# Two graph layers on eight cores: the opening, the boundary between two batches and the closing are rearranged

## The chip, the cores and the metric

The kernel runs on the 8 cores of one Trainium2 chip, each of which works on 2 of the 16 batches and shares nothing with the others. The metric is the device time of the slowest core in microseconds (us). The engines of a core are TensorE (PE in the profile), VectorE (DVE), ScalarE (ACT), GpSimd (POOL) and SyncE (SP), which here issues DMAs only. The program is written as one instruction stream for each engine, with semaphores between them, so the order on an engine is the order of the text.

## The reference, cut to what matters

```python
def _L0_gnn_ref(hidden, adj, a0, a1, a2, a3, bias):
    h = hidden
    def e_of(a):
        return _leaky(jnp.einsum('bid,bjd->bij', h * a[:, 0], h))
    alpha = jnp.where(adj == 1, e_of(a0), neg_inf)
...
    alpha = jax.nn.sigmoid(alpha)
    return jnp.einsum('bij,bjd->bid', alpha, h) + bias

def _L1_gnn_ref(X, A, W, a_src, a_dst):
    Wh = (X @ W).reshape(B, N, H, F)
    e_src = jnp.einsum('bnhf,hf->bnh', Wh, a_src)
    e_dst = jnp.einsum('bjhf,hf->bjh', Wh, a_dst)
    e = jax.nn.leaky_relu(e_src[:, :, None, :] + e_dst[:, None, :, :], LRELU_ALPHA)
    alpha = jax.nn.softmax(jnp.where((A > 0)[..., None], e, NEG_INF), axis=2)
    Hout = jax.nn.elu(jnp.einsum('bijh,bjhf->bihf', alpha, Wh))
    return Hout.reshape(B, N, H * F)

x = _layernorm(x + _L0_gnn_ref(x, adj, ...))
x = _layernorm(x + _L1_gnn_ref(x, adj, ...))
```

x is 16 x 1024 x 256 in float32; adj, 16 x 1024 x 1024 in int32, is symmetric and holds 0 and 1, so of layer 0's four kinds only the first occurs; with H = 4 heads of F = 64.

## The kernel before, in words

A batch's 1024 rows are 8 tiles of 128 rows (t = 0 to 7). It goes through three stages, and `over_batches` weaves the next batch's first steps (`prepare`) into the last stage of a batch, and the last steps of a batch (`finish`) into the first stage of the next.

**Score stage (layer 0).** The scores are symmetric, so for tile t TensorE computes only the columns from t on (`score`, L972). ScalarE squashes them with two Tanh (`squash`, L638, L639), VectorE takes their maximum (`leak`, L1231; in batch 0 it adds 1 as well, L1234), ScalarE writes the float16 high part (`high_alpha`, L652; in batch 1 it also adds 1, L653), GpSimd the low part (`split_alpha`, L510, L506), VectorE masks both with the adjacency (`mask_own`, L1243), TensorE turns the blocks right of the diagonal (`turn`, L991), VectorE masks the turned ones (`mask_turned`, L1298), and TensorE adds up the tile's output in 24 matmuls (`add_up`, L1012). VectorE adds x and takes the statistics (`take_sum`, L1308 to L1314), GpSimd the root's inverse (`scale_rows`, L518), VectorE normalises (L1320). The adjacency becomes a 0/1 mask by one comparison a tile: by VectorE for tiles 0 to 3 (`build_edge`, L1208) and by ScalarE for 4 to 7 (`late_edge`, L665). In batch 0 each tile's adjacency comes as a near half (columns 0 to 511) and a far half; VectorE and ScalarE take the near ones as said, ScalarE all far halves (`far_edge`, L669). In batch 0, ahead of the x1 stage, `square_norms` (TensorE) and `extend_weights` (VectorE, L1188 to L1197) prepare the second layer's weights.

**x1 stage.** TensorE turns the normalised rows (`turn_x1`, L1026), ScalarE writes their high part (`x1_part`, L759), VectorE the low part (L1326), and TensorE multiplies by W (`value`, L1039).

**Step stage (layer 1).** 4 heads x 8 tiles are 32 steps. ScalarE makes a tile's 128x1024 factors (`lift`, L815), VectorE masks them (`make_step`, L1422), and TensorE multiplies them by the values (L1123, L1127). In a head's first steps the sums of the head before are taken from PSUM (`take_head`, L1476, L1479, after step 4) and the softmax sums inverted (`invert`, L1548, L1550, after step 5; L1557 multiplies by them for the last two heads of the closing batch).

**Boundary.** While batch 0's last steps run, batch 1's first scores are made. Batch 0's output is finished inside batch 1's score stage: GpSimd divides (`divide`, L573), ScalarE takes Exp and Relu over 2048 columns (`finish`, L866, L869), GpSimd adds quarters (L584), VectorE adds and takes statistics (L1578, L1584, L1586), and ScalarE and VectorE normalise (L873, L1581).

**Checks.** The kernel checks its inputs' ranges and falls back to a general path by a flag. For batch 1 ScalarE does this with `check_adj` (L716, 7 in the score stage's second half and after it, one later) and `check_x` (L705).

**Closing.** For the last batch, heads 0 and 1 are divided by GpSimd. Heads 2 and 3 are inverted and multiplied by VectorE, squashed by ScalarE (`grow_closing`, L797) and added by VectorE (`finish_closing`, L1605, L1608; `add_closing`, L1599). Statistics of columns 0 to 127 (L1538) come ahead of the last `take_head`, those of 128 to 255 (L1619) after it; L1622 combines them. GpSimd takes variance plus eps and the power (`scale_closing`, L563, L565), half by half; VectorE makes the shift (L1631) and normalises tiles 0, 1, 4, 5 (L1634), ScalarE 2, 3, 6, 7 (`normalise_closing`, L859); SyncE stores four pieces of 256 KB (`store_closing`, L441).

## Time and profile before

| what | value |
|---|---|
| median of 3 runs | 242.42 us (242.31 to 242.49) |
| profiled execution, its own time | 242.2 us |
| its span on the slowest core (core 3) | 240.4 us |
| spans of cores 0 to 3 (one die) | 240.2, 240.2, 240.2, 240.4 us |
| spans of cores 4 to 7 (the other) | 239.3, 239.7, 239.1, 239.2 us |
| granted TensorE clock, die medians | 0.961 and 0.966 |
| busy: TensorE / VectorE / ScalarE / GpSimd | 85% / 82% / 77% / 26% |

The execution's own time is its span and 1.8 us around it. The profile page holds busy shares, the span in 40 slices, the chain of waits that ended last, and the costliest groups of instructions. The trace's timeline gives each row the start, the duration, engine, line, operation, buffers (written<-read), shape, count, and in brackets the idle time before it with what ended it; a row "xN" sums N instructions back to back. L numbers are lines of the kernel before, unless they stand in the change.

The stages on core 3 are: opening to about 25 us, batch 0's score stage to 56, x1 and steps to 121, batch 1's score stage to 158, x1 and steps to 223, closing to 234, then the last stores.

### The profile page before, as it was taken

What the parts mean: (1) busy time and instruction counts of PE and PEld (TensorE: products, weight loads), DVE (VectorE), ACT (ScalarE), POOL (GpSimd) and SP (SyncE); (2) the same over time, 40 slices, a digit from 0 to 9 for tenths busy, and PEclk for the clock granted to TensorE, in tenths of its full rate; (3) what the DMA queues carried; (4) which work ended last, traced back from release to release, by engine and by line L of the source; (5) the groups of instructions that cost most, each with busy time, mean ns of one, the idle gap of its engine ahead of it and who ended that gap; (6) DMA issues with size and microseconds to landing.
All of it is one profiled execution on the core that took longest, in us unless ns stands there. A gap on an engine that the chain in (4) does not pass through costs nothing.

```text
span 240.4 us, 7307 instructions; the slowest of 8 cores (239.1 to 240.4 us)
## 1 busy us (share of the span) xinstructions
PE 204.1 (85%) x3006; PEld 177.7 (74%) x3006; DVE 197.9 (82%) x457; ACT 184.0 (77%) x280; POOL 62.0 (26%) x90
## 2 busy tenths in 40 slices
PE   8696989998989899979979869997999999799000
PEld 8253779996659799979857649886789999799000
DVE  1896689978699999999977599986599999989870
ACT  2779999795569998958899975977589999791130
POOL 2323356474000000000073785634000022220040
PEclk9997999999999999999999979999999999999855
DMA  6999204103992000003000000010200000000023
GB/s 141 297 305 315 85 1 131 47 4 97 329 292 74 3 3 3 3 3 90 5 0 3 0 0 3 0 61 30 87 5 1 3 3 5 0 4 5 0 77 106
DMA packets 7522, 15.76 MB, mean 66 GB/s; under 512 B 795, under 2 KB 3132, under 8 KB 7228
## 3 DMA queue, kind: packets, MB, share of 16 engines
q1 hardware_dynamic: 7340, 15.24, 20.5%
q8 instruction: 25, 0.41, 0.7%
q14 instruction: 13, 0.11, 0.2%
q10 hardware_dynamic: 144, 0.00, 0.0%
HBM read 13.15 MB, written 2.10 MB: 63 GB/s over the span
## 4 chain that ended last, share of the span: by engine, by line
PE 35%; DVE 18%; ACT 17%; issue 12%; DVEq 7%; ACTq 3%; DMA 3%; POOL 2%; POOLq 1%; SPq 0%
PE ps L1012 13%; PE ps L1123 9%; ACT alpha L815 6%; PE ps L1039 3%; DVE weights L1422 3%; PE ps L1127 3%; DMA x_cols<-in_xT_halves 3%; PE ps L972 2%; DVEq L1521 2%; ACT ps L639 1%; ACT alpha L638 1%; ACT edge L665 1%; PE ps L1026 1%; DVE alpha L1231 1%; ACTq L718 1%
## 5 line engine op out<-in xcount | busy, mean ns | idle before, releaser
L1123 PE MATMUL ps<-step_rhs,weights 128*128 128x130 f16 x1024 | 82.6, 219 | 3.8 <-DVE weights L1422 3.6
L1123 PEld LDWEIGHTS ps<-step_rhs,weights 128*128 128x128 f16 x1024 | 63.6, 97 | 5.0 <-DVE weights L1422 2.4
L815 ACT ACTIVATE alpha<-weights,dst_steep 128x1024 bf16<-128x1024 f32 x58 | 62.7, 1138 | 5.9 <-DVE weights L1422 5.1
L1127 PE MATMUL ps<-edge_rhs,edge 128*128 128x65 f16 x768 | 67.1, 193 | 0.0
L1127 PEld LDWEIGHTS ps<-edge_rhs,edge 128*128 128x128 f16 x768 | 58.9, 97 | 0.0
L1012 PE MATMUL ps<-x_parts,weights 128*128 128x256 f16 x384 | 46.1, 279 | 2.5 <-DVE x_rows L1308 2.5
L1012 PEld LDWEIGHTS ps<-x_parts,weights 128*128 128x128 f16 x384 | 37.9, 100 | 7.6 <-issue 2.8
L510 POOL TENSOR_TENSOR values<-alpha,values 128x896 f16<-128x896 f32 (+7 forms) x15 | 19.0, 1268 | 84.4 <-ACT alpha L653 70.8
L1422 DVE TENSOR_TENSOR weights<-alpha,edge 128x1024 f16<-128x1024 bf16 x58 | 39.6, 708 | 0.6 <-ACT alpha L815 0.6
L716 ACT ACTIVATE step_rhs<-adj_cols,minus_one 128x1024 f16<-128x1024 int32 x15 | 17.1, 1140 | 0.4
L1243 DVE TENSOR_TENSOR weights<-values,edge 128x2048 f16<-128x2048 f16 (+7 forms) x16 | 12.9, 807 | 3.2 <-POOL values L510 2.1
L972 PE MATMUL ps<-cols_hi,gated_hi 128*128 128x512 f16 (+3 forms) x44 | 11.1, 336 | 4.1 <-ACT gated_hi L681 2.1
L1231 DVE TENSOR_TENSOR alpha<-alpha,ps 128x896 f32<-128x896 f32 (+7 forms) x15 | 10.8, 718 | 3.9 <-ACT ps L639 3.8
L573 POOL TENSOR_TENSOR prod_full<-prod_full,inv_sum 128x512 f32<-128x512 f32 x3 | 3.9, 1302 | 34.0 <-DVE inv_sum L1550 34.0
L638 ACT ACTIVATE alpha<-ps 128x896 f32<-128x896 f32 (+7 forms) x15 | 9.2, 612 | 4.3 <-PE ps L972 2.6
L1039 PE MATMUL ps<-W_hi,x_parts 128*128 128x264 f16 x64 | 12.0, 276 | 0.0
L972 PE MATMUL ps<-cols_hi,gated_lo 128*128 128x512 f16 (+3 forms) x44 | 11.1, 337 | 0.6 <-DVE gated_lo L1249 0.6
L972 PE MATMUL ps<-cols_lo,gated_hi 128*128 128x512 f16 (+3 forms) x44 | 11.1, 337 | 0.0
L991 PE MATMUL ps<-ident_half,values 128*128 128x128 f16 x112 | 8.6, 219 | 3.0 <-POOL values L510 2.9
L1298 DVE TENSOR_TENSOR weights<-ps,edge 128x1792 f16<-128x1792 f16 (+6 forms) x14 | 9.5, 681 | 1.4 <-PE ps L991 1.4
L518 POOL TENSOR_TENSOR rstd<-var,minus_half 128x1 f32<-128x1 f32 x16 | 10.0, 627 | 2.3
L991 PEld LDWEIGHTS ps<-ident_half,values 128*128 128x128 f16 x112 | 6.9, 98 | 4.9 <-POOL values L510 4.3
(190 smaller groups left out, 384.9 us busy)
## 6 DMA issues: line engine op xcount, KB each, us to landing
adj_cols<-in_adjT SPq DMA_DIRECT2D x9, 512.0 KB, 9.7
adj_cols<-in_adjT_halves SPq DMA_DIRECT2D x6, 512.0 KB, 12.3
x_cols<-in_xT_halves SPq DMA_DIRECT2D x4, 512.0 KB, 5.1
x_rows<-in_x_tiles SPq DMA_DIRECT2D x2, 1024.0 KB, 11.3
out<-prod_leak SPq DMA_DIRECT2D x2, 512.0 KB, 3.3
out<-x_rows SPq DMA_DIRECT2D x4, 256.0 KB, 2.6
adj_cols<-in_adjT_halves SPq DMA_DIRECT2D x2, 256.0 KB, 10.7
W_ext<-in_W SPq DMA_DIRECT2D x1, 256.0 KB, 13.4
```

The costliest lines, as they stand in the source:

```text
L510: nc.gpsimd.tensor_tensor(alpha_parts[:, t % 2, 1, 0:width], alpha[:, t % 2, 0:width], alpha_parts[:, t % 2, 0, 0:width], ALU.subtract).th ...
L716: nc.scalar.activation(unused[:, 0:N], adj_cols[:, t, :], ACT.Relu, bias=minus_one[:], accum_out=seen[:, t:t + 1]).then_inc(adj_checked, 1)
L815: nc.scalar.activation(above[:, k % RING, :], src_all[:, h, :], ACT.Relu, bias=dst_steep[:, t, h:h + 1], scale=STEEP).then_inc(above_ready, 1)
L972: last = nc.tensor.matmul(dst, lhs[:, c, own], rhs[:, c, cut], start=(n == 0), stop=(n == len(terms) - 1))
L991: last = nc.tensor.transpose(turned_parts(t)[:, part, j * P:(j + 1) * P], alpha_parts[:, t % 2, part, (j + 1) * P:(j + 2) * P], ident_half[:])
L1012: nc.tensor.matmul(total, weight_parts[:, w, j, t * P:(t + 1) * P], x_parts[:, r, j, :], start=(n == 0), stop=False)
L1039: last = nc.tensor.matmul(ps[:, 4 + t % 2, 0:DX], cols[:, t, c, :], w[:, c, :], start=(n == 0), stop=(n == len(terms) - 1))
L1123: last = nc.tensor.matmul(bank[:, at:at + 2 * F1], step[:, n % STEPS, own], step_rhs[:, part, j, h, :], start=(h >= 1 and i % 3 == 0 and j ...
L1127: last = nc.tensor.matmul(bank[:, at + F1:at + 2 * F1], edge[:, j, own], edge_rhs[:, part, j, h, :], start=False, stop=(j == RT - 1 and pa ...
L1231: last = nc.vector.tensor_tensor(own, own, score_banks(t)[:, 0:width], ALU.max)
L1243: last = nc.vector.tensor_tensor(weight_parts[:, :, t, t * P:N], alpha_parts[:, t % 2, :, 0:width], edge[:, t:t + 1, t * P:N].to_broadcast ...
L1422: nc.vector.tensor_tensor(step[:, n % STEPS, :], above[:, k % RING, :], edge[:, n % RT, :], ALU.min).then_inc(step_ready, 1)
```

## The change

The diff is cut to its core; the functions' other edits only carry the new counts of semaphores.

```diff
+    FAR_BY_VECTOR = 3
...
-                        for t in LATE_EDGES:
+                        for t in late_edges_of(b):
                             late_edge(b, t)
-                        far_edge(1)
...
                 for t in range(2, RT):
-                    high_alpha(b, t - 1)
                     if b == 0 and t == 2:
                         copy_x_low(0)
                         copy_x_low(1)
+                    high_alpha(b, t - 1)
                     if later(b) and t == 2:
                         for late in LATE_EDGES[1:]:
                             late_edge(b, late)
                     squash(b, t)
-                    if b == 0 and t in (2, 3):
-                        for far in range(2, 5) if t == 2 else range(5, RT):
+                    if b == 0 and t in (3, 4):
+                        for far in range(FAR_BY_VECTOR + 1, 6) if t == 3 else range(6, RT):
                             far_edge(far)
                     if t == RT - 1:
                         high_alpha(b, t)
...
                     elif t == 3:
                         finish_last(1)
                     elif closing(b):
-                        check_adj(t - 4)
+                        if t >= 6:
+                            check_adj(t - 6)
...
-                for t in range(RT - 4, RT - 2):
+                for t in range(2 if closing(b) else RT - 4, RT - 2):
                     check_adj(t)
                 if closing(b):
                     check_x()
...
+                def grow_late():
+                    act.wait_ge(late_inverted, 1)
+                    for t in range(RT):
+                        last = nc.scalar.activation(closing_out[:, t, H - 2, :], attended[:, t, H - 2, 0:F], ACT.Relu,
+                                                    scale=inv_sum[:, t, H - 2:H - 1])
+                    last.then_inc(late_relu, 1)
+                    for t in range(RT):
+                        last = nc.scalar.activation(closing_exp[:, t, H - 2, :], attended[:, t, H - 2, 0:F], ACT.Exp,
+                                                    scale=inv_sum[:, t, H - 2:H - 1])
+                    last.then_inc(closing_grown, 1)
...
+            def take_roots(half):
+                cut = slice(half * RT // 2, (half + 1) * RT // 2)
+                act.wait_ge(closing_var, half + 1)
+                nc.scalar.activation(root1[:, cut], moments1[:, cut, 1], ACT.Sqrt, bias=eps[:, 0:1]).then_inc(closing_root, 1)
...
+            def close():
+                nc.scalar.activation(root1[:, 0:1], eps[:, 0:1], ACT.Sqrt)
+                act.drain()
+                take_roots(0)
+                normalise_closing(0, range(1, RT // 4))
+                normalise_closing(0, range(RT // 4, RT // 2))
+                take_roots(1)
+                normalise_closing(1, range(3 * RT // 4, RT))
+                act.drain()
+                act.dma_start(out[B - 1].rearrange("(t p) d -> p t d", p=P)[:, 3 * RT // 4:RT, :], x_rows[:, 3 * RT // 4:RT, :]
+                              ).then_inc(stored, 16)
...
-                for c in range(KT):
-                    last = nc.tensor.matmul(ps[:, 4, 0:D], ones[:], W_sq[:, c, 0:D], start=(c == 0), stop=(c == KT - 1))
+                for k in range(KT):
+                    for c in range(KT):
+                        last = nc.tensor.matmul(ps[:, 4, k:k + 1], W_sq[:, c, k * P:(k + 1) * P], ones[:, 0:1],
+                                                start=(c == 0 and k == 0), stop=(c == KT - 1 and k == KT - 1), skip_group_check=True)
...
+                elif b == 0 and t == 3:
+                    pe.wait_ge(first_banks_free, 1)
...
+            def build_far(t):
+                dve.wait_ge(far_adj_in[group_of(t)], 16)
+                nc.vector.tensor_scalar(edge[:, t, HN:N], adj_cols[:, t, HN:N], 1.0, None, ALU.is_equal).then_inc(far_built, 1)
...
                 elif later(b):
                     leak(b, 1)
+                    low_first(b)
...
+            def low_first(b):
+                dve.wait_ge(alpha_high, b * RT + 1)
+                nc.vector.scalar_tensor_tensor(alpha_parts[:, 0, 1, :], alpha[:, 0, :], 1.0, alpha_parts[:, 0, 0, :], ALU.add, ALU.subtract
+                                               ).then_inc(first_low, 1)
...
-                def take_sum(t):
-                    add_last(t)
+                def free_sum(t):
+                    finish_last(("added", t))
                     if t == 0:
                         dve.wait_ge(x_rows_in, b * 16 + 16)
                     dve.wait_ge(summed, b * RT + t + 1)
                     nc.vector.scalar_tensor_tensor(x1_rows[:, t, :], ps[:, 6 + t % 2, 0:D], 0.5, x_rows[:, t, :],
                                                    ALU.mult, ALU.add).then_inc(sum_taken, 1)
+
+
+                def take_sum(t):
+                    if b == 0 or t == RT - 1:
+                        free_sum(t)
+                    add_last(t)
                     dve.drain()
...
+                    build_far(1)
+                    leak(b, 1)
                 mask_own(b, 0)
                 if b == 0:
-                    leak(b, 1)
                     mask_turned(0)
...
+                    if s >= 3 and later(b):
+                        free_sum(s - 3)
+                    if b == 0 and s + 1 <= FAR_BY_VECTOR:
+                        build_far(s + 1)
                     if s + 1 < RT:
                         leak(b, s + 1)
...
+                def split_next_x(piece):
+                    cut = slice(piece * RT // 4, (piece + 1) * RT // 4)
+                    last = nc.vector.tensor_tensor(x_parts[:, 1, cut], x_rows[:, cut], x_parts[:, 0, cut], ALU.subtract)
+                    if piece == 3:
+                        last.then_inc(x_split, 1)
...
-                    if b + 1 < B and h == 2 and t == 7:
-                        split_next_x()
+                    if b + 1 < B and h == 3 and t < 4:
+                        split_next_x(t)
                     if h >= 1 and t == 4:
                         take_head(h - 1)
-                    if h >= 1 and t == 5 and not (closing(b) and h == H - 1):
+                    if h >= 1 and t == 5:
                         invert(b, h - 1)
                     if closing(b) and h == 2 and t == 6:
                         add_closing(0)
                 if closing(b):
-                    invert(b, H - 2)
-                    finish_closing(H - 2)
                     add_closing(1)
-                if closing(b):
+                    finish_late()
                     dve.drain()
                     for t in range(RT):
-                        nc.vector.bn_stats(closing_stats[:, t, 0, :], x_rows[:, t, 0:D // 2])
+                        nc.vector.bn_stats(closing_stats[:, t, 0, :], x_rows[:, t, 0:(H - 1) * F])
...
+            def finish_late():
+                own = closing_out[:, :, H - 2, :]
+                dve.wait_ge(late_relu, 1)
+                nc.vector.tensor_tensor(own, own, x1_by_head[:, :, H - 2, :], ALU.add)
+                dve.wait_ge(closing_grown, H - 1)
+                dve.drain()
+                nc.vector.scalar_tensor_tensor(own, closing_exp[:, :, H - 2, :], 1.0, own, ALU.min, ALU.add)
...
+            def invert_roots(half):
+                cut = slice(half * RT // 2, (half + 1) * RT // 2)
+                dve.wait_ge(closing_root, half + 1)
+                nc.vector.reciprocal(rstd1[:, cut], root1[:, cut])
+                dve.drain()
+                nc.vector.scalar_tensor_tensor(shift1[:, cut], moments1[:, cut, 0], -1.0, rstd1[:, cut], ALU.mult, ALU.mult
+                                               ).then_inc(closing_shift, 1)
...
+                nc.vector.tensor_reduce(worst[:, CHECK_AT[9]:CHECKS], inv_sum[:], AX_XY, ALU.max)
...
+                invert_roots(0)
+                gather(1)
+                normalise_rows(BY_VECTOR[0])
+                invert_roots(1)
+                normalise_rows(BY_VECTOR[1])
```

In words, it makes seven edits:

1. **Opening.** VectorE builds the near masks of tiles 0 to 6 (before 0 to 3) and the far masks of tiles 1 to 3, ScalarE the near mask of tile 7 and the far ones of 4 to 7, later. VectorE's `leak(1)` goes ahead of `mask_own(0)`; TensorE's `score(3)` waits for the maximum of `leak(1)` only. ScalarE's `copy_x_low` goes ahead of `high_alpha(1)`.
2. **Norms.** `square_norms` gives 2 columns in place of 256, and the maximum over them reads 2.
3. **First low part of batch 1.** VectorE makes it right after `leak(1)`, ahead of `take_head(3)`; ScalarE's L653 and GpSimd's L510 of tile 0 go.
4. **Sums.** In batch 1, VectorE's L1308 goes ahead of the same round's `leak` and of L1578.
5. **Split of x.** One 128x2048 operation (L1460, after step 7 of head 2) becomes four of 128x512, after steps 0 to 3 of head 3.
6. **Checks of batch 1.** `check_adj` leaves rounds 4 and 5 of ScalarE's score loop; five instead of three stand between the last `high_alpha` and `check_x`.
7. **Closing.** Head 2 is inverted after step 5 of head 3, as other heads are; its multiplication goes, and ScalarE takes 8 Relu and 8 Exp of 128x64 with the inverse as scale. Statistics are split 192 and 64 columns. The least of the sums is no longer taken; the largest inverse is. ScalarE takes Sqrt, and VectorE the reciprocal; Sqrt needs another function table, loaded by a Sqrt of one column ahead. VectorE normalises tiles 0, 4, 5, ScalarE the five others; SyncE stores three pieces, ScalarE's queue the last.

VectorE at the boundary; before (L1231 is `leak`, L1476 and L1479 `take_head(3)`, L1243 `mask_own(0)`, L1548 and L1550 `invert`):

```order
L1208 TENSOR_SCALAR edge<-adj_cols 128x1024 x4
L1231 TENSOR_TENSOR alpha<-alpha,ps 128x1024
L1231 TENSOR_TENSOR alpha<-alpha,ps 128x896
L1476 TENSOR_TENSOR boosted<-ps,exp_src 128x390
L1476 TENSOR_TENSOR boosted<-ps,exp_src 128x130
L1479 TENSOR_TENSOR prod_full<-boosted,ps 128x6x65
L1479 TENSOR_TENSOR prod_full<-boosted,ps 128x2x65
L1243 TENSOR_TENSOR weights<-values,edge 128x2x1024
L1548 TENSOR_SCALAR inv_sum<-prod_full 128x8
L1550 RECIPROCAL inv_sum<-inv_sum 128x8
L1298 TENSOR_TENSOR weights<-ps,edge 128x2x7x128
```

and now (L1294 is `low_first`, L1283 `leak`, L1555 and L1558 `take_head(3)`, L1305 `mask_own(0)`):

```order
L1256 TENSOR_SCALAR edge<-adj_cols 128x1024 x4
L1283 TENSOR_TENSOR alpha<-alpha,ps 128x1024
L1283 TENSOR_TENSOR alpha<-alpha,ps 128x896
L1294 SCALAR_TENSOR_TENSOR values<-alpha,values 128x1024
L1555 TENSOR_TENSOR boosted<-ps,exp_src 128x390
L1555 TENSOR_TENSOR boosted<-ps,exp_src 128x130
L1558 TENSOR_TENSOR prod_full<-boosted,ps 128x6x65
L1558 TENSOR_TENSOR prod_full<-boosted,ps 128x2x65
L1305 TENSOR_TENSOR weights<-values,edge 128x2x1024
L1625 TENSOR_SCALAR inv_sum<-prod_full 128x8
L1627 RECIPROCAL inv_sum<-inv_sum 128x8
L1362 TENSOR_TENSOR weights<-ps,edge 128x2x7x128
```

One operation of 128x1024 came in between `leak(1)` and `take_head(3)`; the rest kept its order.

ScalarE at the end of batch 1's score stage; before (L716 is `check_adj`, L705 `check_x`, L759 `x1_part`, L873 normalises batch 0's output):

```order
L638 ACTIVATE alpha<-ps 128x128
L639 ACTIVATE ps<-ps 128x128
L652 ACTIVATE values<-alpha,ones 128x128
L653 ACTIVATE alpha<-alpha,ones 128x128
L716 ACTIVATE step_rhs,seen<-adj_cols,minus_one 128x1024 x3
L705 ACTIVATE step_rhs,seen<-x_cols 128x2048
L759 ACTIVATE x_parts<-ps 128x256 x2
L873 ACTIVATE prod_leak<-prod_leak,shift,rstd 128x256 x4
L716 ACTIVATE step_rhs,seen<-adj_cols,minus_one 128x1024
```

and now (L729 is `check_adj`, L718 `check_x`, L773 `x1_part`):

```order
L650 ACTIVATE alpha<-ps 128x128
L651 ACTIVATE ps<-ps 128x128
L666 ACTIVATE values<-alpha,ones 128x128
L667 ACTIVATE alpha<-alpha,ones 128x128
L729 ACTIVATE step_rhs,seen<-adj_cols,minus_one 128x1024 x5
L718 ACTIVATE step_rhs,seen<-x_cols 128x2048
L773 ACTIVATE x_parts<-ps 128x256 x2
L914 ACTIVATE prod_leak<-prod_leak,shift,rstd 128x256 x4
L729 ACTIVATE step_rhs,seen<-adj_cols,minus_one 128x1024
```

Two checks more stand ahead of `check_x` and of the first `x1_part`.

VectorE at the end of the last head; before (L1422 is `make_step`, L1605 and L1608 `finish_closing(2)`, L1599 `add_closing(1)`, L1476 `take_head(3)`):

```order
L1422 TENSOR_TENSOR weights<-alpha,edge 128x1024 x3
L1548 TENSOR_SCALAR inv_sum<-prod_full 128x8
L1550 RECIPROCAL inv_sum<-inv_sum 128x8
L1557 TENSOR_TENSOR prod_full<-prod_full,inv_sum 128x8x64
L1605 SCALAR_TENSOR_TENSOR x_rows<-prod_full,x_rows 128x8x64
L1608 SCALAR_TENSOR_TENSOR x_rows<-x_cols,x_rows 128x8x64
L1599 SCALAR_TENSOR_TENSOR x_rows<-x_cols,x_rows 128x8x64
L1538 BN_STATS closing_stats<-x_rows 128x6 x8
L1476 TENSOR_TENSOR boosted<-ps,exp_src 128x390
```

and now (L1498 is `make_step`, L1625 and L1627 `invert(2)`, L1678 `add_closing(1)`, L1684 and L1687 `finish_late`, L1555 `take_head(3)`):

```order
L1498 TENSOR_TENSOR weights<-alpha,edge 128x1024
L1625 TENSOR_SCALAR inv_sum<-prod_full 128x8
L1627 RECIPROCAL inv_sum<-inv_sum 128x8
L1498 TENSOR_TENSOR weights<-alpha,edge 128x1024 x2
L1678 SCALAR_TENSOR_TENSOR x_rows<-x_cols,x_rows 128x8x64
L1684 TENSOR_TENSOR x_rows<-x_rows 128x8x64
L1687 SCALAR_TENSOR_TENSOR x_rows<-x_cols,x_rows 128x8x64
L1615 BN_STATS closing_stats<-x_rows 128x6 x8
L1555 TENSOR_TENSOR boosted<-ps,exp_src 128x390
```

The inversion moved ahead of the last two steps, the multiplication is gone, and `add_closing(1)` comes ahead of head 2's additions.

## Rows read from the trace of the kernel before

**Rows 1.** The page: its head, and the chain of waits by engine.

```profile
span 240.4 us, 7307 instructions; the slowest of 8 cores (239.1 to 240.4 us)
...
PE 35%; DVE 18%; ACT 17%; issue 12%; DVEq 7%; ACTq 3%; DMA 3%; POOL 2%; POOLq 1%; SPq 0%
```

**Rows 2.** Timeline (start, duration in us), VectorE in the opening, core 3.

```profile
16.69 1.09 DVE L1208 TENSOR_SCALAR edge<-adj_cols 128x512 f16<-128x512 int32 x3
18.82 1.23 DVE L1243 TENSOR_TENSOR weights<-values,edge 128x2048 f16<-128x2048 f16 x1 [1.04 <-POOL values L506]
```

**Rows 3.** Timeline, GpSimd in the opening.

```profile
17.51 1.27 POOL L506 TENSOR_TENSOR values<-alpha,values 128x512 f16<-128x512 f32 x1 [1.02 <-ACT values L627]
```

**Rows 4.** Timeline, VectorE, end of batch 0's score stage.

```profile
53.05 0.41 DVE L1188 TENSOR_REDUCE worst<-ps 128x1 f32<-128x256 f32 x1
...
53.96 2.03 DVE L1195 SCALAR_TENSOR_TENSOR W_lo<-W_ext,W_hi 128x16 f16<-128x16 f32 x1
...
56.66 0.41 DVE L1308 SCALAR_TENSOR_TENSOR x_rows<-ps,x_rows 128x256 f32<-128x256 f32 x1
```

**Rows 5.** Timeline, GpSimd, the same stretch.

```profile
53.83 2.13 POOL L469 TENSOR_TENSOR cols_lo<-x_cols,cols_hi 128x1024 f16<-128x1024 f32 x1
```

**Rows 6.** Timeline, VectorE, start and middle of batch 1's score stage.

```profile
121.66 0.76 DVE L1476 TENSOR_TENSOR boosted<-ps,exp_src 128x390 f32<-128x390 f32 x2 [1.76 <-PE ps L1127]
...
124.72 1.71 DVE L1548 TENSOR_SCALAR inv_sum<-prod_full 128x8 f32<-128x8 f32 x1
...
137.15 0.69 DVE L1231 TENSOR_TENSOR alpha<-alpha,ps 128x512 f32<-128x512 f32 x1 [1.97 <-ACT ps L639]
137.75 1.69 DVE L1243 TENSOR_TENSOR weights<-values,edge 128x1280 f16<-128x1280 f16 x1
```

**Rows 7.** Timeline, GpSimd, the same stretch.

```profile
123.91 2.49 POOL L510 TENSOR_TENSOR values<-alpha,values 128x896 f16<-128x896 f32 x1 [0.68 <-ACT alpha L653]
...
139.82 1.16 POOL L510 TENSOR_TENSOR values<-alpha,values 128x512 f16<-128x512 f32 x1 [1.06 <-ACT alpha L653]
```

**Rows 8.** TensorE's add-up: of batch 1's tile 0 (timeline), and all (the page's groups).

```profile
140.25 4.45 PE L1012 MATMUL ps<-x_parts,weights 128*128 128x256 f16 x24 [1.96 <-DVE x_rows L1308]
...
L1012 PE MATMUL ps<-x_parts,weights 128*128 128x256 f16 x384 | 46.1, 279 | 2.5 <-DVE x_rows L1308 2.5
```

**Rows 9.** Timeline, ScalarE, end of batch 1's score stage and x1 stage.

```profile
149.89 0.40 ACT L652 ACTIVATE values<-alpha,ones 128x128 f16<-128x128 f32 x1 [0.54 <-DVE alpha L1231]
...
150.49 1.13 ACT L716 ACTIVATE step_rhs<-adj_cols,minus_one 128x1024 f16<-128x1024 int32 x1
...
154.44 1.91 ACT L705 ACTIVATE step_rhs<-x_cols 128x2048 f16<-128x2048 f32 x1
...
157.64 0.66 ACT L759 ACTIVATE x_parts<-ps 128x256 f16<-128x256 f32 x2 [1.20 <-PE ps L1026]
...
161.75 0.17 ACT L772 ACTIVATE sd<-ps 128x8 f32<-128x8 f32 x1
161.81 0.39 ACT L774 ACTIVATE values<-ps 128x256 f32<-128x256 f32 x1
...
165.74 0.38 ACT L759 ACTIVATE x_parts<-ps 128x256 f16<-128x256 f32 x1
```

**Rows 10.** The same view of core 4 (the other die).

```profile
164.79 0.38 ACT L759 ACTIVATE x_parts<-ps 128x256 f16<-128x256 f32 x1
```

**Rows 11.** Timeline, VectorE, the closing.

```profile
216.22 1.89 DVE L1422 TENSOR_TENSOR weights<-alpha,edge 128x1024 f16<-128x1024 bf16 x3
...
221.66 1.65 DVE L1538 BATCH_NORM_STATS2 closing_stats<-x_rows 128x6 f32<-128x128 f32 x8
223.45 0.76 DVE L1476 TENSOR_TENSOR boosted<-ps,exp_src 128x390 f32<-128x390 f32 x2
```

**Rows 12.** Timeline, ScalarE, the end of the closing.

```profile
232.84 1.09 ACT L859 ACTIVATE x_rows<-x_rows,shift,rstd 128x256 f32<-128x256 f32 x2 [0.30 <-DVE shift L1631]
```

**Rows 13.** Groups of instructions, ScalarE's table load: busy us, mean ns, idle before.

```profile
L681 ACT ACT_TABLE_LOAD x1 | 1.3, 1283 | 2.6 <-DVE gate L1161 2.6
```

149 lines of the change are left out of this document (81 added, 68 removed).

## Prediction, made before the changed kernel was run

> **What bounds the kernel now.** I read the chain of waits first, since it tells which engines the end hangs on. It names TensorE for 35% of the span, VectorE for 18% and ScalarE for 17% [rows 1]: no engine binds everywhere, so each edit is priced in its own stretch. The change leaves the long step stages, where TensorE works without pause, as they are. It touches the places where TensorE waits, and there I read the timelines of VectorE, ScalarE and GpSimd side by side, looking for the idle time before each row and what ended it, and for small operations with long durations. The profiled execution took 242.2 us, the median is 242.42; its span is 240.4 us [rows 1]. Cores of the second die end about 1 us sooner, so a gain on one die alone is capped by the other.
>
> **Opening (edit 1).** VectorE builds near masks in rows of 3 at 1.09 us, 0.36 each, and then idles 1.04 us for GpSimd's first low part [rows 2], which runs from 17.51 for 1.27 us [rows 3]. The change puts four more masks into this idle time, three near and one far, some 1.4 us, and `leak(1)` (about 1.2 us) ahead of `mask_own(0)`. VectorE and GpSimd hold each other up when both read the on-chip memory (see the norms), so I let GpSimd in for its 1.27 us. Then the four masks end at 20.1, `leak(1)` at about 21.8, as now (1.8 us from 19.96 or so), and `score(3)` with it. `mask_own(0)`, which took 1.23 us from 18.82 [rows 2], and the first turned mask come later, but before VectorE's next wait for GpSimd, which absorbs them. What is left on the path is one far mask of 0.34 more ahead of `leak(2)`, less a little that the relieved ScalarE gives: **+0.25**, with ends -0.2 (ScalarE's relief reaches TensorE) and +0.6 (nothing is absorbed but the 1.04).
>
> **Norms (edit 2).** VectorE's maximum over 256 columns takes 0.41 us, and the operation of 16 columns that follows as the fifth takes 2.03, from 53.96 to 55.99 [rows 4]: GpSimd had begun a 128x1024 subtraction at 53.83, which took 2.13 [rows 5]. An operation of this size costs under 0.2 us elsewhere, so it waited for GpSimd. With two columns the maximum ends about 0.25 sooner, and the 16-column operation would start at 53.71, 0.12 ahead of GpSimd. Then VectorE is free at 54.2 and its L1308 waits only for TensorE, which has that sum ready at about 56.05: 56.66 - 56.05 = **-0.6**. The other end is 0, if GpSimd still comes first. TensorE's four one-column products stand where it waits anyway: nothing.
>
> **Start of batch 1 (edits 3 and 4).** The new 128x1024 operation on VectorE takes some 1.3 us (GpSimd's of 896 columns took 2.49, with waits [rows 7]) and lies in the 1.76 us in which VectorE waits for TensorE's last step [rows 6]: nothing, and the first turn and the third squash no longer wait for GpSimd. But GpSimd's next low part starts about 0.9 us sooner, and `mask_own(0)` now waits for that one to end, where before the inversion did (L1548 took 1.71 us until 126.40, when GpSimd's 2.49 from 123.91 ended [rows 6, 7]). So the inversion comes at most 0.3 us sooner, and what hangs on it (GpSimd's division, ScalarE's Exp) too. Further on `leak(4)` at 137.15 had idled 1.97, and `mask_own(3)` took 1.69 [rows 6], held up by one of GpSimd's additions; all that shifts by 0.3. The next low part (139.82 [rows 7]) is then ready just when VectorE adds its quarter. If GpSimd gets in first, VectorE's sums come 0.5 us later than before; if not, 0.5 sooner. I take the middle of the two.
>
> **Split of x (edit 5).** Four pieces of the same columns, each between two steps of VectorE, in place of one: the same work, in a stretch in which TensorE is behind. Nothing; the ends are plus or minus 0.3.
>
> **Checks (edit 6).** The last `high_alpha` starts at 149.89, three checks run from 150.49 to 154.44, 1.32 each, `check_x` takes 1.91, and the first `x1_part` starts at 157.64 after 1.20 us of idle time for TensorE [rows 9]. Two checks more are +2.64. ScalarE's score loop waits for TensorE in rounds 4 and 5, so leaving them out there gives nothing back. The idle time absorbs 1.20, and the ends of the paragraph on batch 1 move the start by -0.5 to +0.3; the first `x1_part` comes 0.9 to 1.8 us later. Behind it ScalarE goes on to `x1_part(5)` at 165.74 [rows 9] with few waits for TensorE, which absorb some 0.6 more: **+0.3 to +1.2, taken as +0.7** for edits 3, 4 and 6 together.
>
> **Closing (edit 7).** Head 3's steps 5 to 7 run on VectorE at 216.22 to 218.11 [rows 11]; the inversion now follows step 5, and ScalarE can start at 217.5. Its 16 operations of 128x64 with a scale from memory have no row. The nearest is 128x128 with a bias from memory, two in 0.60 us from 149.89 [rows 9], 0.30 each, of which 64 columns are 0.05; the lower end is an 8-column one that the next follows after 0.06 [rows 9], with the 64 columns 0.11. I take 0.24, near the first: Relu ends at 219.5, Exp at 221.5. VectorE adds at 222.2. The eight statistics of 128 columns took 1.65 us [rows 11]; for 192 I take 2.15 (between no growth and 2.5 in proportion). So `take_head(3)` starts at 224.5 instead of 223.45 [rows 11], +1.05. After it: the second statistics have 64 columns for 128 (-0.3), one reduction replaces three small operations (-0.35), ScalarE's root and VectorE's reciprocal, 0.2 each and a hand-over, replace GpSimd's sum and power (-0.5). But ScalarE now normalises five tiles, the last two behind the second root. Before, the last of ScalarE's ended at 232.84 + 1.09 = 233.93 [rows 12], 10.48 us after the start of `take_head(3)`; I get 10.25. A store issued by ScalarE saves a hand-over, -0.1. **+0.7**, with ends -0.35 (0.11 each) and +1.3.
>
> The root needs a table load; the only one in this trace takes 1.28 us [rows 13]. By that it is done 5.1 us into the closing, 0.7 ahead of the first variance: hidden. The Trainium skill ("ScalarE: Activation LUTs", "What ACT_TABLE_LOAD costs") says that a switch to another set costs about 1.28 us of load and 1.38 of drain, 2.66 in all; by that the root would be ready 0.6 us after the variance, and the closing +1.3 instead of +0.7. No row here shows the drain.
>
> **Sum.** 0.25 - 0.6 + 0.7 + 0.7 = +1.05. Against the profiled execution 242.2 + 1.05 = 243.25, against the median 243.47, which stands 0.2 above it. I say **243.3**.
>
> **The rivals.**
>
> - *A, faster: the first sums come in time.* TensorE idled 1.96 us before the add-up of batch 1's tile 0, and its 24 matmuls took 4.45 us, where 24 of the whole kernel's 384 in 46.1 us make 2.9 [rows 8]. Core 4 is 0.95 us ahead of core 3 at the same `x1_part` [rows 10, 9]. VectorE's L1308, now taken first, ends that idle time sooner; if the clock then stays up, the first die wins 0.95, though the other one caps that at about 0.8, and the two checks hide behind TensorE. It decides if the first `x1_part` starts at 157.6 or before. For it: L1308 stood behind three operations. Against: the collision with GpSimd at 137 to 140. Time: 242.42 + 0.25 - 0.6 - 0.8 + 0.65 = **241.9**.
> - *B, no change: ScalarE's small operations are cheap.* At 0.11 each the closing gives 0.35: 242.42 + 0.25 - 0.6 + 0.7 - 0.35 = **242.4**. For it: 8-column operations at 0.06. Against: the row with an operand from memory.
> - *C, slower still: the norms still lose the race.* 0.12 us decides. Then 242.42 + 0.25 + 0 + 0.7 + 0.7 = **244.1**.
> - *The change does less than it says:* the order shows that it does move the inversion, the checks and the first low part, so only the sizes are open.
>
> **How the numbers follow.** Forecast 0.38 (it needs three middle values to hold), A 0.25, B 0.22, C 0.15. What a measurement of this kernel can tell from no change is about 0.2%, 0.48 us, that is 241.94 to 242.90. Of A some 0.18 is faster, of B 0.07, of the forecast 0.02: faster 0.27. Of A 0.07, of B 0.10, of the forecast 0.05: same 0.22. The rest, slower 0.51. The range reaches down to A with a closing at nothing (241.2) and up to C with the checks' upper end (244.6); alone, the forecast has 242.6 to 244.2.
>
> **What would show it.** In the changed profile: the 16-column operation after the norms under 0.3 us (else C); the first `x1_part` of batch 1 near 158.5, with no idle time before it (a start before 157.6 with a wait for TensorE is A); the add-up of tile 0 in 4.4 or 2.8 us; 16 small ScalarE operations over 3.8 us or under 2 (B); from the end of the last `make_step` to the closing's `take_head(3)` 6.4 us instead of 5.3; the table load ended ahead of the first variance. I am wrong if VectorE and GpSimd do not hold each other up as I read it, or if ScalarE's score loop does use what rounds 4 and 5 free.

## The result, and the profile after

The changed kernel takes 244.78 us (median of 4 runs, 244.70 to 245.62), the kernel before 242.39 (4 runs, 242.31 to 242.49). The ratio is 1.0106, with a 95% interval from 1.0083 to 1.0129. The forecast was 243.3 with a range of 241.2 to 244.6: the sign held, the size was more than twice what was forecast, and the time lies just above the range. In four executions below, cores of one die show a granted clock down to 0.80 to 0.85 instead of 0.96 and the time is 12 to 17 us longer; they are left out of every median.

The profiled execution took 244.7 us. This is the head of its page and its chain of waits by engine (the page is that of the slowest core, here core 6; before it was core 3):

```profile
span 242.9 us, 7336 instructions; the slowest of 8 cores (241.7 to 242.9 us)
...
DVE 33%; ACT 22%; PE 18%; DVEq 9%; issue 6%; ACTq 4%; DMA 2%; POOL 1%; SPq 0%
```

TensorE held 35% of the chain before and VectorE 18% [rows 1]; now TensorE holds 18%, VectorE 33% and ScalarE 22%. The time went to waits of TensorE for the other two. The second die has lost its lead of 1 us too: all cores now end between 241.7 and 242.9.

All rows below are of core 3, as those ahead of the prediction, if nothing else is said. First VectorE in the opening, and TensorE some tiles later:

```profile
16.69 3.05 DVE L1256 TENSOR_SCALAR edge<-adj_cols 128x512 f16<-128x512 int32 x6
19.84 0.43 DVE L1265 TENSOR_SCALAR edge<-adj_cols 128x512 f16<-128x512 int32 x1
20.18 1.08 DVE L1283 TENSOR_TENSOR alpha<-alpha,ps 128x896 f32<-128x896 f32 x1
21.36 0.63 DVE L1288 TENSOR_SCALAR alpha<-alpha 128x896 f32<-128x896 f32 x1
...
40.98 0.42 DVE L1283 TENSOR_TENSOR alpha<-alpha,ps 128x256 f32<-128x256 f32 x1 [0.63 <-ACT ps L651]
```

```profile
46.24 2.78 PE L1060 MATMUL ps<-x_parts,weights 128*128 128x256 f16 x24 [0.51 <-DVE x_rows L1372]
```

The masks (L1256, L1265) and `leak(1)` stand where the prediction put them. What it did not have comes at 40.98: VectorE waits 0.63 us for ScalarE at tile 6, and at 46.24 TensorE waits 0.51 for VectorE, in a stretch (36 to 56 us) in which it had no pause of that size before.

VectorE in the norms, where [rows 4] had the 16-column operation at 2.03 us:

```profile
53.90 0.15 DVE L1236 TENSOR_REDUCE worst<-ps 128x1 f32<-128x2 f32 x1
...
54.55 0.17 DVE L1243 SCALAR_TENSOR_TENSOR W_lo<-W_ext,W_hi 128x16 f16<-128x16 f32 x1
...
56.80 0.42 DVE L1372 SCALAR_TENSOR_TENSOR x_rows<-ps,x_rows 128x256 f32<-128x256 f32 x1 [1.33 <-PE ps L1064]
```

```profile
54.68 2.13 POOL L489 TENSOR_TENSOR cols_lo<-x_cols,cols_hi 128x1024 f16<-128x1024 f32 x1
```

It takes 0.17 now and starts 0.13 us ahead of GpSimd's subtraction, and L1372 waits for TensorE, as forecast.

VectorE at the boundary, then GpSimd and TensorE there, which answer to [rows 6 to 8]:

```profile
120.41 1.23 DVE L1294 SCALAR_TENSOR_TENSOR values<-alpha,values 128x1024 f16<-128x1024 f32 x1
121.80 0.76 DVE L1555 TENSOR_TENSOR boosted<-ps,exp_src 128x390 f32<-128x390 f32 x2 [0.16 <-issue]
...
123.56 2.68 DVE L1305 TENSOR_TENSOR weights<-values,edge 128x2048 f16<-128x2048 f16 x1 [0.16 <-issue]
...
135.96 0.42 DVE L1372 SCALAR_TENSOR_TENSOR x_rows<-ps,x_rows 128x256 f32<-128x256 f32 x1 [0.82 <-POOL prod_leak L595]
137.11 0.69 DVE L1283 TENSOR_TENSOR alpha<-alpha,ps 128x512 f32<-128x512 f32 x1 [0.72 <-ACT ps L651]
137.71 1.70 DVE L1305 TENSOR_TENSOR weights<-values,edge 128x1280 f16<-128x1280 f16 x1
139.33 1.38 DVE L1657 SCALAR_TENSOR_TENSOR prod_leak<-x_parts,prod_leak 128x256 f32<-128x256 f32 x1
...
143.14 1.31 DVE L1305 TENSOR_TENSOR weights<-values,edge 128x1024 f16<-128x1024 f16 x1
```

```profile
139.24 1.18 POOL L530 TENSOR_TENSOR values<-alpha,values 128x512 f16<-128x512 f32 x1 [0.51 <-ACT alpha L667]
```

```profile
138.10 2.78 PE L1060 MATMUL ps<-x_parts,weights 128*128 128x256 f16 x24
142.58 0.49 PE L1039 MATMUL ps<-ident_half,values 128*128 128x128 f16 x6 [0.93 <-DVE weights L1362]
```

Two things are to be seen. The add-up of tile 2 starts at 138.10 with no wait and takes 2.78 us, where it started at 140.25 after 1.96 us of idle time and took 4.45 [rows 8]: the mechanism of rival A is there. (Rows 8 and the prediction call this add-up that of tile 0. It is batch 1's third, that of tile 2; tile 0's began at 128.32 with no wait.) And the gain is gone one tile later. GpSimd's low part of tile 4 starts at 139.24, just ahead of VectorE's addition L1657, which is due at 139.33 and takes 1.38 us where it took 0.41; TensorE waits 0.93 for what follows.

ScalarE at the end of that stage ([rows 9] of before):

```profile
150.50 0.40 ACT L666 ACTIVATE values<-alpha,ones 128x128 f16<-128x128 f32 x1 [1.88 <-DVE alpha L1283]
...
151.10 1.13 ACT L729 ACTIVATE step_rhs<-adj_cols,minus_one 128x1024 f16<-128x1024 int32 x1
...
157.70 1.91 ACT L718 ACTIVATE step_rhs<-x_cols 128x2048 f16<-128x2048 f32 x1
159.78 0.66 ACT L773 ACTIVATE x_parts<-ps 128x256 f16<-128x256 f32 x2
```

Five checks fill 151.10 to 157.70, and the first `x1_part` (L773) starts with no wait for TensorE, 2.14 us later than before.

The closing, ScalarE and then VectorE ([rows 11 to 13]):

```profile
219.25 2.02 ACT L809 ACTIVATE x_rows<-prod_full,inv_sum 128x64 f32<-128x64 f32 x8 [1.10 <-DVE inv_sum L1627]
221.18 2.00 ACT L813 ACTIVATE x_cols<-prod_full,inv_sum 128x64 f32<-128x64 f32 x8
229.32 0.64 ACT L823 ACTIVATE x_cols<-prod_full 128x512 f32<-128x512 f32 x1 [6.14 <-DVE prod_full L1636]
229.97 1.28 ACT L892 ACT_TABLE_LOAD   x1
231.26 0.20 ACT L892 ACTIVATE root<-eps 128x1 f32<-128x1 f32 x1
232.22 0.30 ACT L883 ACTIVATE root<-moments,eps 128x4 f32<-128x4 f32 x1 [0.76 <-DVE moments L1714]
...
235.34 1.09 ACT L888 ACTIVATE x_rows<-x_rows,shift,rstd 128x256 f32<-128x256 f32 x2 [0.48 <-DVE shift L1704]
```

```profile
223.28 0.69 DVE L1687 SCALAR_TENSOR_TENSOR x_rows<-x_cols,x_rows 128x512 f32<-128x512 f32 x1 [1.28 <-ACT x_cols L813]
224.04 2.18 DVE L1615 BATCH_NORM_STATS2 closing_stats<-x_rows 128x6 f32<-128x192 f32 x8
226.37 0.77 DVE L1555 TENSOR_TENSOR boosted<-ps,exp_src 128x390 f32<-128x390 f32 x2
```

The small operations follow each other after 0.25 us (the forecast took 0.24), eight statistics of 192 columns take 2.18 us (2.15), and the table load runs under VectorE's work.

To compare kernels I use stretches between two instructions that all of them have, in each kernel's own profiled execution, as the median over the eight cores. (The opening on a core shifts by up to 2 us with the arrival of its inputs, so absolute times mislead.)

| us, median of 8 cores | before | changed |
|---|---|---|
| first leak to the norms | 40.21 | 41.04 |
| norms to the first value product | 3.75 | 2.92 |
| from there to `take_head(3)` of batch 0 | 64.87 | 64.98 |
| from there to the last high part of batch 1 | 28.02 | 28.70 |
| from there to the first `x1_part` | 7.37 | 9.28 |
| `take_head(3)` to the last `x1_part` | 45.03 | 47.01 |
| last `x1_part` to the last `take_head` | 56.27 | 57.56 |
| from there to the end of ScalarE's normalising | 10.48 | 10.07 |

Before, the row of `take_head(3)` to the last `x1_part` is 45.5 on cores 0 to 3 (one die) and 44.5 on cores 4 to 7. The opening is +0.83, the norms -0.83, batch 0's steps +0.11, the boundary +1.98, the closing +1.29 and -0.41 and, after the normalising, about -0.2 in the medians. The sum is +2.8, and the cores' mean span went from 239.8 to 242.4; the slowest core's from 240.4 to 242.9.

### The profile page after: what moved, and what is told of

Same layout as the page of the kernel before. It is cut to its first block, busy times and chain, and to the rows that moved or that the text cites. A ratio compares the mean times of both kernels' runs of the same rounds, so it can differ in the third digit from the quotient of the medians.

```text
span 242.9 us, 7336 instructions; the slowest of 8 cores (241.7 to 242.9 us)
## 1 busy us (share of the span) xinstructions
PE 202.6 (83%) x3010; PEld 176.5 (73%) x3010; DVE 200.5 (83%) x466; ACT 185.7 (76%) x293; POOL 57.6 (24%) x85
## 4 chain that ended last, share of the span: by engine, by line
DVE 33%; ACT 22%; PE 18%; DVEq 9%; issue 6%; ACTq 4%; DMA 2%; POOL 1%; SPq 0%
ACT alpha L841 7%; PE ps L1171 6%; DVE weights L1498 5%; ACT step_rhs L729 4%; PE ps L1060 3%; PE ps L1087 3%; DMA x_cols<-in_xT_halves 2%; DVE weights L1305 2%; DVE alpha L1283 2%; DVE edge L1256 2%; DVEq L1543 2%; PE ps L1175 2%; DVEq L1600 2%; ACT step_rhs L718 2%; DVEq L1380 2%
## 5 line engine op out<-in xcount | busy, mean ns | idle before, releaser
L1060 PE MATMUL ps<-x_parts,weights 128*128 128x256 f16 x384 | 44.5, 273 | 1.8 <-DVE weights L1362 1.1
L1060 PEld LDWEIGHTS ps<-x_parts,weights 128*128 128x128 f16 x384 | 36.8, 98 | 7.0 <-DVE weights L1362 1.5
L1498 DVE TENSOR_TENSOR weights<-alpha,edge 128x1024 f16<-128x1024 bf16 x58 | 40.1, 711 | 0.5 <-ACT alpha L841 0.5
L530 POOL TENSOR_TENSOR values<-alpha,values 128x896 f16<-128x896 f32 (+6 forms) x14 | 16.5, 1179 | 86.0 <-ACT alpha L667 71.6
L729 ACT ACTIVATE step_rhs<-adj_cols,minus_one 128x1024 f16<-128x1024 int32 x15 | 17.1, 1141 | 0.6
L1305 DVE TENSOR_TENSOR weights<-values,edge 128x2048 f16<-128x2048 f16 (+7 forms) x16 | 15.0, 937 | 1.0 <-POOL values L530 0.8
L1283 DVE TENSOR_TENSOR alpha<-alpha,ps 128x896 f32<-128x896 f32 (+7 forms) x15 | 10.8, 718 | 4.2 <-ACT ps L651 4.1
L1017 PE MATMUL ps<-cols_hi,gated_hi 128*128 128x512 f16 (+3 forms) x44 | 10.6, 322 | 4.2 <-ACT gated_hi L695 1.6
L1017 PE MATMUL ps<-cols_hi,gated_lo 128*128 128x512 f16 (+3 forms) x44 | 10.5, 321 | 0.8 <-DVE gated_lo L1311 0.8
L1017 PE MATMUL ps<-cols_lo,gated_hi 128*128 128x512 f16 (+3 forms) x44 | 10.5, 321 | 0.6 <-DVE cols_lo L1324 0.6
L666 ACT ACTIVATE values<-alpha,ones 128x896 f16<-128x896 f32 (+6 forms) x7 | 5.0, 715 | 7.3 <-DVE alpha L1283 7.3
```

The costliest lines, as they stand in the source:

```text
L530: nc.gpsimd.tensor_tensor(alpha_parts[:, t % 2, 1, 0:width], alpha[:, t % 2, 0:width], alpha_parts[:, t % 2, 0, 0:width], ALU.subtract).th ...
L729: nc.scalar.activation(unused[:, 0:N], adj_cols[:, t, :], ACT.Relu, bias=minus_one[:], accum_out=seen[:, t:t + 1]).then_inc(adj_checked, 1)
L1017: last = nc.tensor.matmul(dst, lhs[:, c, own], rhs[:, c, cut], start=(n == 0), stop=(n == len(terms) - 1))
L1060: nc.tensor.matmul(total, weight_parts[:, w, j, t * P:(t + 1) * P], x_parts[:, r, j, :], start=(n == 0), stop=False)
L1283: last = nc.vector.tensor_tensor(own, own, score_banks(t)[:, 0:width], ALU.max)
L1305: last = nc.vector.tensor_tensor(weight_parts[:, :, t, t * P:N], alpha_parts[:, t % 2, :, 0:width], edge[:, t:t + 1, t * P:N].to_broadcast ...
```

## The experiments

The edits were applied to the kernel before one by one, so a kernel can hold any set of them. Each run stands beside runs of the kernel before on its own chip: 242.41 us in the first four, 242.51 in the last four.

**All edits but the checks (6).** Its edit against the changed kernel:

```diff
                     elif closing(b):
-                        if t >= 6:
-                            check_adj(t - 6)
+                        check_adj(t - 4)
...
-                for t in range(2 if closing(b) else RT - 4, RT - 2):
+                for t in range(RT - 4, RT - 2):
```

> All edits but 6: the checks of batch 1 stand where they stood before, one in each of rounds 4 to 7 of ScalarE's score loop, three behind the last high part. Theory (two checks more on the path ahead of the first x1_part cost most of what the boundary lost): x1_part(0) comes 2.0 us sooner relative to take_head(3) than in the changed kernel, with a wait for TensorE before it again, and the time is about 242.9 (242.5 to 243.4). Rival (the boundary lost by VectorE and GpSimd colliding over the early low part of tile 4, and by the sums ahead of leak; the checks are only in the shadow of that): the time stays at 244.2 or more.

Measured: 242.01 us (9 runs), ratio 0.9983 (0.9967 to 1.0000), so 2.8 us less than the changed kernel. The last high part came 27.12 us after `take_head(3)` instead of 28.70, the first `x1_part` 6.64 after it instead of 9.28, the last `x1_part` 43.77 instead of 47.01. So the checks do cost more than the theory said (242.01 against 242.5 to 243.4), and its rival falls as put, since the time did not stay at 244.2. But the mechanism is only half right: the first `x1_part` came 4.2 us sooner, not 2.0, and it did not wait for TensorE. Of the 3.24 us won up to the last `x1_part`, 1.58 lie ahead of the checks behind the last high part, in the score loop, and this the theory did not have. The run with one check back in round 4 takes it up.

**All edits but the opening (1).** The functions of edit 1 are as before.

> All edits but 1: the opening is that of the kernel before. Theory (VectorE's four more masks in the opening cost 0.67 us, the mean over cores of the start of the norms): 244.1 (243.9 to 244.3), the norms start at about 53.15 on all cores. Rival (the cores' spread in the opening is the inputs' arrival, not the masks): 244.6 to 244.9.

Measured: 243.73 us (5 runs), ratio 1.0061 (1.0036 to 1.0086), 1.05 less than the changed kernel and below the stated range; the two ratios' intervals just touch, so the trace is the firmer witness. The norms start 39.80 us after the first leak, instead of 41.04 with the change and 40.21 before it. Edit 1 costs 1.24 in the trace. The kernel before loses 0.41 of it in another way, which the last section shows.

**All edits but the closing (7).**

> All edits but 7: the closing is that of the kernel before. Theory (in the traces the closing lost 1.29 us ahead of the last take_head, won 0.42 behind it and 0.50 at the stores): 244.4, and the last take_head starts about 1.2 us sooner. Rival (the closing as a whole is a gain that the earlier losses hide): 245.0 or more.

Measured: 245.30 us (4 runs), ratio 1.0132 (1.0100 to 1.0165). By the time alone this is the rival: edit 7 would be a gain of 0.5. The trace speaks against it: the last `take_head` did come 1.17 us sooner (56.39 instead of 57.56), the normalising ended 0.41 later (10.48), and behind it the two differ by 0.05 only (6.07 and 6.02), where the theory had 0.50 for the stores. The time was lost elsewhere, where no instruction differs: 0.41 in the opening (41.45) and 0.34 in batch 0's steps (65.32). VectorE's timeline of core 1 has an issue wait in each:

```profile
28.28 0.56 DVE L1269 TENSOR_SCALAR alpha<-alpha 128x768 f32<-128x768 f32 x1 [0.49 <-issue]
...
70.20 0.70 DVE L1494 TENSOR_TENSOR edge_rhs<-values,exp_leak 128x520 f16<-128x520 f32 x1 [0.43 <-issue]
```

By the stretches in which its instructions differ, edit 7 costs 0.7 us: from the last `x1_part` to the end of a core 72.94 us without it and 73.66 with it, and in the kernel before 72.97. In the whole time the two waits, 0.75 us together, hide that, its slowest core (1) also lost 0.56 us in the boundary to a lower granted clock, and the two ratios' intervals overlap widely.

**The norms alone (2), on the kernel before.**

> The kernel before with edit 2 alone. Theory (VectorE's 16-column operation gets ahead of GpSimd's subtraction, which won 0.83 us between the norms and the first value product in the traces): 241.6 (241.4 to 241.8), the 16-column operation under 0.3 us. Rival (the later score stages absorb the gain, or the race is lost without edit 1's shift): 242.2 to 242.5.

Measured: 242.05 us (8 runs), ratio 0.9979 (0.9965 to 0.9994). The 16-column operation takes 0.17 or 0.18 us on every core, and the stretch from the norms to the value product 3.04 instead of 3.75. The median gains 0.4 and the ratio says 0.5, where the trace shows 0.7: between the two theories, and the sign is right. The profiled execution shows what can eat such a gain. Six of its cores, three of them of the second die, ran the add-up of tile 2 at a granted clock of 0.5 and took 45.5 us from `take_head(3)` to the last `x1_part`; the other two took 44.5. And on its slowest core (4) TensorE waited 2.52 us in the opening for ScalarE, whose input came late, and ran the next matmuls at a granted clock of 0.5 as well: 41.38 us from the first leak to the norms instead of 40.21.

**One check back in round 4.** The changed kernel, still with five checks behind the last high part:

```diff
-                        if t >= 6:
-                            check_adj(t - 6)
+                        if t in (4, 7):
+                            check_adj(t // 7)
```

> The changed kernel with one move: check_adj(0) goes from round 6 of ScalarE's score loop to round 4; five checks stay behind the last high part. Theory (without a check in round 4 ScalarE's high part of tile 4 comes 0.9 us sooner, GpSimd's low part of that tile starts at 138.98 instead of 139.88 and gets ahead of VectorE's addition L1657, which then takes 1.37 instead of 0.41 us; all later rounds are that much late): L1657 takes 0.41, the last high part comes 1.3 to 1.6 us sooner after take_head(3), the time is 243.4 to 243.8. Rival (the whole cost of edit 6 is the two checks on the path, the rounds are late because of the sums ahead of leak): 244.5 to 244.9.

(Its two starts of the low part are those of core 4, in the changed kernel and in the run with all checks back.) Measured: 243.62 us (10 runs), ratio 1.0045 (1.0027 to 1.0063), 1.16 less than the changed kernel. VectorE on core 0, the mask of tile 3, the addition and the next mask:

```profile
137.17 1.70 DVE L1305 TENSOR_TENSOR weights<-values,edge 128x1280 f16<-128x1280 f16 x1
138.78 0.41 DVE L1657 SCALAR_TENSOR_TENSOR prod_leak<-x_parts,prod_leak 128x256 f32<-128x256 f32 x1
...
141.63 0.69 DVE L1305 TENSOR_TENSOR weights<-values,edge 128x1024 f16<-128x1024 f16 x1
```

and GpSimd there:

```profile
139.24 1.16 POOL L530 TENSOR_TENSOR values<-alpha,values 128x512 f16<-128x512 f32 x1 [1.06 <-ACT alpha L667]
```

L1657 has ended at 139.19 when GpSimd starts at 139.24. (All events of this core come about 0.5 us earlier than those of core 3 above. Counted from the start of `take_head(3)`, L1657 is due after 17.54 us in both kernels, and GpSimd starts after 17.45 in the changed one and after 17.99 here.) L1657 takes 0.41 us, the mask after it 0.69 instead of 1.31, and the last high part comes 27.11 us after `take_head(3)`, 1.59 sooner, as in the run with all checks back. The number of checks behind the last high part is the same (9.28 us to the first `x1_part`). The last `x1_part` comes 45.42 us after `take_head(3)` instead of 47.01, and the two further checks behind the high part make the rest of the way down to 43.77. So one check in round 4, which costs ScalarE 1.3 us, makes the stage 1.6 us shorter, since it holds the high part back until VectorE has gone first. This is the cause of the first half, shown; the rival (all of it is the two checks) falls.

**Far masks early.** The changed kernel with ScalarE's far masks 4 to 7 in rounds 2 and 3 again:

```diff
-                    if b == 0 and t in (3, 4):
-                        for far in range(FAR_BY_VECTOR + 1, 6) if t == 3 else range(6, RT):
+                    if b == 0 and t in (2, 3):
+                        for far in range(FAR_BY_VECTOR + 1, 6) if t == 2 else range(6, RT):
```

> The changed kernel with ScalarE's far masks 4 to 7 in rounds 2 and 3, as before the change, instead of 3 and 4. Theory (the opening loses 1.2 us, of which 0.7 come at tiles 5 and 6, where VectorE waits 0.63 us for ScalarE, which the four masks made late): the norms start 40.4 us after the first leak instead of 41.0, the time is 244.1 to 244.4. Rival (VectorE's four more masks are the loss): the norms stay at 41.0 and the time at 244.6 to 244.9.

Measured: the norms start 40.19 us after the first leak, 0.85 sooner, and VectorE's wait of 0.63 is gone:

```profile
40.05 0.55 DVE L1362 TENSOR_TENSOR weights<-ps,edge 128x768 f16<-128x768 f16 x1
40.59 0.42 DVE L1283 TENSOR_TENSOR alpha<-alpha,ps 128x256 f32<-128x256 f32 x1
```

The time is 244.88 us in 4 runs that lie between 243.88 and 246.32, ratio 1.0114 (1.0075 to 1.0153): they are too far apart to tell 0.85 us. The trace supports the theory, the times decide nothing.

**The edits without 1 and 6.**

> Edits 2, 3, 4, 5 and 7 without 1 and 6. Theory (the losses of the opening, 1.05 us by all_but_opening, and of the checks, 2.72 by all_but_checks, add up, and the rest is a gain): 244.78 - 1.05 - 2.72 = 241.0 (240.7 to 241.3). Rival (each of the two hides part of the other): 241.6 to 242.1.

Measured: 240.86 us (6 runs), ratio 0.9920 (0.9890 to 0.9950). The sum of the two losses foretold 241.0: they add up. Edits 2, 3, 4, 5 and 7 are 1.6 us faster than the kernel before and 3.9 faster than the changed one. A wait of 0.41 us of the kernel before is gone from the opening, which no edit was aimed at, but one of 0.42 stands on the path of the boundary in its place (next run). Edit 7 costs 0.7 us by its stretches; the kernel with 2, 3, 4 and 5 alone was not run. The stretches: 39.80, 3.04, 64.97, 27.12, 6.64, 43.77, 57.43, 10.07, in the order of the table.

**And a check in ScalarE's wait.**

```diff
                     if t == RT - 1:
+                        if closing(b):
+                            check_adj(t - 4)
                         high_alpha(b, t)
```

The check leaves its place behind the high part.

> gains_only with check_adj(3) of batch 1 between the last squash and the last high part, where ScalarE idled 1.87 us in all_but_checks, so two instead of three checks stand behind it. Theory (the checks behind the last high part are the path to the first x1_part, which had no idle time ahead of it): 0.3 to 0.8 us less than gains_only, 240.4, with a wait for TensorE before the first x1_part. Rival (TensorE is the bound there): within 0.1 us of gains_only.

Measured: 240.69 us (6 runs), ratio 0.9920 (0.9896 to 0.9944), no difference from the run before. The first `x1_part` did come 0.73 us sooner, and waits for TensorE, on core 0:

```profile
153.89 0.66 ACT L762 ACTIVATE x_parts<-ps 128x256 f16<-128x256 f32 x2 [0.67 <-PE ps L1061]
...
160.87 0.38 ACT L762 ACTIVATE x_parts<-ps 128x256 f16<-128x256 f32 x1 [1.10 <-PE ps L1061]
```

The last one stays at 43.77 us: at 160.87 ScalarE waits 1.10 us for TensorE's turned rows, and what was won waits there. The rival's number holds, but not its reason. TensorE is not the bound, for it waits itself, for VectorE, and VectorE has a wait that ends on nothing but its own issue:

```profile
160.43 0.41 PE L1061 MATMUL ps<-ident,x_rows 128*128 128x128 f32 x2 [1.15 <-DVE x_parts L1376]
```

```profile
159.40 0.18 DVE L1364 BATCH_NORM_AGGREGATE moments<-stats 128x2 f32<-128x6 f32 x1 [0.42 <-issue]
```

The chain of waits from 140 to 160 us on this core is VectorE's alone: masks, sums and statistics of the last tiles. So the checks cost nothing any more, and what is left to win in this stage is VectorE's work.

Not tried: edit 7's two halves apart (the small operations and the 192 columns, against the roots and the stores), and edits 3 and 4 apart.

## Why the prediction was right or wrong

Of the four terms of the sum, the norms and the closing came as costed. The opening was +0.83 for +0.25 and the boundary +1.98 for +0.7, and these two carry the miss.

**The opening (forecast +0.25).** Mis-sized: edit 1 costs 1.24 us in the trace and 1.05 in time. (The +0.83 is less by luck: a wait of 0.41 us of the kernel before went away with the edit, as the last section shows.) The step that failed is the last term, "one far mask of 0.34 more ahead of `leak(2)`, less a little that the relieved ScalarE gives": ScalarE was not relieved where it counted. Its four far masks moved one round later, into a stretch without slack, and made its squash of tile 6 late. The run with the far masks early gives 0.85 of the 1.24 back, and the 0.39 left are near the 0.34 of the far mask. I had costed the instructions that VectorE gained and not those that ScalarE kept and moved.

**The norms (forecast -0.6).** Right in its mechanism, with 0.83 us in the changed kernel: VectorE won the race by 0.13 us, as worked out (0.12). Alone it brought 0.7 in the trace and 0.4 to 0.5 in the time, so the whole of a term measured on one core did not reach the slowest core.

**Start of batch 1 (edits 3 and 4).** The low part lay in VectorE's wait for nothing, right; the mask after it took 2.68 us behind GpSimd, right. The prediction saw that L1657 and GpSimd's low part of tile 4 would meet and named both results ("0.5 us later than before; if not, 0.5 sooner"). It took the middle, and this is a step that failed: such a race has two ends and no middle. GpSimd won by 0.09 us, on every core. It was also too cheap: lost or won it moves the last high part by 1.59 us, since in the later rounds the chain of waits is VectorE's, which has no idle time to absorb it.

**The checks (forecast, with edits 3 and 4, +0.7).** "Two checks more are +2.64" was right (9.11 - 6.46 = 2.65 us from the last high part to the end of `check_x`), and so was the first `x1_part` with no wait. The statement that leaving the checks out of rounds 4 and 5 "gives nothing back" was wrong in a way that the list of what would prove me wrong had: it did change the loop, for the worse, since the check in round 4 was what kept the two engines apart. This step failed too, and a row of the kernel before showed it. On its core 3 the high part of tile 4 starts right behind the check of round 4, while VectorE's maximum [rows 6] had ended at 137.84; so it was the check that held the high part back:

```profile
137.04 1.13 ACT L716 ACTIVATE step_rhs<-adj_cols,minus_one 128x1024 f16<-128x1024 int32 x1
...
138.40 0.72 ACT L652 ACTIVATE values<-alpha,ones 128x512 f16<-128x512 f32 x1
```

The boundary is +1.98 in the medians, +1.5 on cores 0 to 3 and +2.5 on cores 4 to 7, which I had priced by core 3 alone. It splits into -1.26 for edits 3 and 4 (43.77 against 45.03), +1.65 for the two checks behind the high part and +1.59 for the lost race. Without the race it would be +0.4, inside the forecast's +0.3 to +1.2.

**The closing (forecast +0.7).** The parts came out as costed: 0.25 for 0.24, 2.18 for 2.15, 1.29 ahead of the last `take_head` for 1.05, and -0.41 behind it for -0.23. From the last `x1_part` to the end of a core it is +0.7 in all, as forecast. The table load took 1.28 us and was done, with its first root, at 231.46, 5.1 us after the start of `take_head`, 0.76 ahead of the root that waits for the variance. The Trainium skill ("ScalarE: Activation LUTs", "What ACT_TABLE_LOAD costs") has 1.38 us of drain beside it, by which the first root would come at about 232.6, an estimate from the page. No such time shows: the load starts 0.01 us after the last Exp ends, and the first root follows it at once. The whole time of the run without edit 7 would say that it is a gain; that run's own waits in the opening and in batch 0's steps account for this.

**The rivals.** A's mechanism came (no wait and no slow matmuls at tile 2, which it calls tile 0) and its result did not, in the changed kernel, where the first `x1_part` started at 159.78. The two checks did not hide behind TensorE: with one of them back the time was still 243.6, and only with both back where they stood (242.01) did it come near A's 241.9. B (cheap small operations) is refuted by 0.25, C (the race of the norms lost) by 0.17.

## What to carry to other kernels

Where two engines hold each other up over memory, the operation that asks a tenth of a microsecond sooner decides, and a filler operation on a third engine may be what keeps them apart: write down such races as two outcomes with the whole later chain in each, never as a mean. Of a step that is moved on an engine, look at where it lands, not only at what its old place gives back. And price a stage on several cores before calling something hidden: here the same stage took 44.5 us on some and 45.5 on others, and the slower one's slack is not the other's.
